# Where ScalarE loads the exponential table again after the first feed-forward block

## The chip, the cores and the metric

The kernel runs on the 8 cores of one Trainium2 chip. Each core works on two of the 16 samples and the cores exchange nothing. The metric is the device time of the slowest core in microseconds (us). The engines are named as in the profile: PE is TensorE, DVE VectorE, ACT ScalarE, POOL GpSimd, SP the engine that issues the loads.

## The reference, cut to what matters

Each sample has 128 rows of 256 numbers. It goes through self-attention with 16 heads, cross-attention with 16 heads, and then twice through a block of local attention (8 heads of width 64) and a gated feed-forward layer. Cut to the second part:

```python
for l in range(2):                                   # layers 0 and 1
    q, k, v = split(shift_token(x) @ wqkv[l])        # "project heads", "project values"
    q, k = l2norm(q) * qs, l2norm(k) * ks            # "squares", "sums", "key norms"
    q, k = rotary(q, k)                              # "rotate", "add keys", "add queries"
    x = x + softmax(q @ k.T * 8, mask) @ v @ wo[l]   # "exponentials": exp
    h = layernorm(shift_token(x)) @ w1[l] + b1[l]    # "first layer"
    a, g = split(h)
    x = x + (a * gelu(g)) @ w2[l] + b2[l]            # "gates": gelu; "second layer"
```

So ACT needs the exponential for both attentions and for local layer 0, gelu for feed-forward layer 0, the exponential again for local layer 1, and gelu again for feed-forward layer 1. Each of the two functions needs its own table in ACT.

## The kernel before, in words

The two samples, 0 and 1, are interleaved by hand, half a block or so apart. The text ORDER (from line 99) lists steps in one sequence for all engines, each line beginning with the sample. Every engine's program walks the same list through `follow` and issues only the steps it has a function for. A step therefore stands behind all earlier steps of the list on its own engine, and semaphores join the engines. Nothing is reordered later: each engine executes its instructions in that order.

The steps of this case, with their engines:

- "exponential table" and "gelu table" (ACT, `load_table`, line 1211) are one activation of a 128x1 column that nobody reads. The table load itself is not written in the kernel: it is inserted ahead of the first activation whose function the table that is in place lacks.
- "exponentials p g" (ACT, line 1158): four activations of 128x128 for one group of four heads, each with an accumulated row sum. They wait for the scaled row maxima (DVE, line 994). Phase 3 is local layer 1, phase 2 local layer 0.
- "project heads 1 0" and "1 1" (PE, line 830) make queries and keys of layer 1, one bank for each group of heads; "squares" (ACT, line 1191) reads the bank and frees nothing, but "rotate" (DVE, lines 1055 and 1058) waits for it. Then come "sums" (DVE, 1045 and 1048), "key norms" (POOL, 1284), "normalise keys" (DVE, 1070) and "transpose heads" (PE, 845), and ACT's "read heads" (1199).
- "transposes" (PE, 741) turn the exponentials of one group; "read transposes" is ACT's copy at 1173; "attend" is PE at 797.
- "local values" (ACT, 1195) copies the values out of a bank that "mask 3 1" (PE, 695) overwrites; the same mask waits for "read heads 1 1". "read rows" (ACT, 1121) and "transpose rows" (PE, 617) open the next layer of a sample.

In ACT's own order, the stretch around the end of feed-forward layer 0 is: sample 1 "gates 0 5" (its last gelu there), sample 0 "gelu table 1", "local values 1", "read heads 1 1", sample 1 "read rows 3", sample 0 "exponentials 3 0", sample 1 "squares 1 0" and "squares 1 1", sample 0 "exponentials 3 1", sample 1 "local values 1", sample 0 "read transposes 3 0", sample 1 "read heads 1 0".

In PE's own order, from there on: sample 0 "mask 3 0", "scores 3 0", sample 1 "transpose rows 3", sample 0 "mask 3 1", "scores 3 1", sample 1 "project heads 1 0", "project heads 1 1", sample 0 "transposes 3 0", sample 1 "project values 1", sample 0 "transposes 3 1", sample 1 "transpose heads 1 0", sample 0 "attend 3 0".

The last lines of ORDER have a further "exponential table 1" of sample 0, which is not touched.

Of the kernel before, what the change touches and what calls it, by code (L numbers as in the profile page):

```python
# [96 lines left out]


ORDER = """
0: exponential table 0, statistics 0  # L100
1: exponential table 1
0: deviations 0, normalise 0, own pairs, transpose rows 0, warming 1, read rows 0, project self keys
1: statistics 0
0: project self queries, masks
1: deviations 0
# [227 lines left out]
0: normalise keys 1 1  # L333
1: second layer 0 4
0: query norms 1 1
1: second layer 0 5
0: transpose heads 1 1, local values 1
1: last sum 0
0: mask 3 0, read heads 1 1, scores 3 0
# [1074 lines left out]
```

## Time and profile before

| | before |
|---|---|
| time, median of 3 runs | 145.57 us (145.42 to 145.95) |
| time of the profiled execution | 144.9 us |
| its span, slowest core | 142.9 us (cores: 142.0 to 142.9) |
| PE busy | 131.2 us, 92% |
| DVE busy | 90.9 us, 64% |
| ACT busy | 79.2 us, 55% |
| POOL busy | 46.1 us, 32% |
| granted TensorE clock | 1.0 of full speed on every core |

The span runs from the first to the last instruction of a core, and the profiled execution's own time is 2.0 us longer than its longest span. Busy time is summed over all instructions of an engine; PE's ends are modelled, so it can look busy somewhat longer than it is.

### The profile page before, as it was taken

Reading aid. Unit: us, or ns where it says so; the run is one execution under the profiler, and the core shown is the slowest. Engines: PE = TensorE matmul, PEld = TensorE weight load, DVE = VectorE, ACT = ScalarE, POOL = GpSimd, SP = SyncE. Lnnn points to the kernel's source line nnn. Section 1 sums busy time; section 2 is a strip of 40 time slices with the busy share of each in tenths; the row PEclk is TensorE's granted clock in tenths of the full one; section 3 lists DMA queues with packets and bytes.
Section 4 is the critical chain, followed back from the end, with each engine's and each line's share of the span. In section 5 each row is a group of like instructions: output and inputs, shape, how many; then the busy total and the mean of one; then the engine's idle time right before and its main releaser. Section 6 shows DMA issues by size and latency. Waiting matters only on the chain.

```text
span 142.9 us, 3557 instructions; the slowest of 8 cores (142.0 to 142.9 us)
## 1 busy us (share of the span) xinstructions
PE 131.2 (92%) x984; PEld 102.7 (72%) x984; DVE 90.9 (64%) x240; ACT 79.2 (55%) x297; POOL 46.1 (32%) x85
## 2 busy tenths in 40 slices
PE   5969998998799899998999999999997898999991
PEld 4666866976666586856676999996783576899990
DVE  0324889887998749988536463289429954754251
ACT  2212899932999424468986231443499378531361
POOL 7110000205930214866824210029305733450000
PEclk9999999999999999999999999999999999999999
DMA  2899942399600000000059995000000000000002
GB/s 61 174 307 341 268 92 62 129 226 303 197 5 5 2 5 0 0 0 0 5 143 318 253 297 189 0 2 0 5 0 0 0 7 0 0 0 0 5 0 73
DMA packets 7585, 12.41 MB, mean 87 GB/s; under 512 B 2364, under 2 KB 6672, under 8 KB 7056
## 3 DMA queue, kind: packets, MB, share of 16 engines
q1 hardware_dynamic: 7136, 12.06, 29.8%
q8 instruction: 9, 0.15, 0.5%
q10 hardware_dynamic: 432, 0.13, 0.4%
q14 instruction: 8, 0.07, 0.2%
HBM read 11.93 MB, written 0.26 MB: 85 GB/s over the span
## 4 chain that ended last, share of the span: by engine, by line
PE 69%; DVE 7%; ACT 5%; issue 5%; DMA 5%; POOL 4%; SPq 2%; DVEq 0%; ACTq 0%; POOLq 0%
PE pair L871 14%; PE pair L830 12%; PE pair L880 7%; PE pair L815 6%; DMA w_self<-in_w_self 5%; ACT probs L1158 4%; PE pair L744 3%; POOL rots_sin L1277 2%; PE pair L732 2%; PE pair L845 2%; PE pair L631 2%; PE pair L797 2%; PE pair L785 2%; PE pair L624 2%; PE pair L741 2%
## 5 line engine op out<-in xcount | busy, mean ns | idle before, releaser
L1158 ACT ACTIVATE probs<-pair,negmax 128x128 f32<-128x128 f32 x64 | 23.2, 437 | 6.3 <-DVE negmax L987 6.3
L830 PE MATMUL pair<-w_qkv,xL 128*128 128x256 f32 (+1 forms) x80 | 22.3, 423 | 0.0
L871 PE MATMUL pair<-hT,w 128*128 128x128 f32 (+1 forms) x176 | 22.0, 275 | 0.0
L871 PEld LDWEIGHTS pair<-hT,w 128*128 128x128 f32 (+1 forms) x176 | 21.4, 190 | 0.7 <-issue 0.2
L1284 POOL TENSOR_TENSOR rn<-ss,minus_half 128x4 f32<-128x4 f32 x16 | 16.6, 1042 | 13.8 <-DVE ss L1048 13.8
L1208 ACT ACTIVATE gate<-pair,b 128x128 f32<-128x128 f32 (+1 forms) x24 | 8.7, 368 | 16.1 <-PE pair L871 16.0
L830 PEld LDWEIGHTS pair<-w_qkv,xL 128*128 128x128 f32 x80 | 14.6, 190 | 4.0 <-issue 2.4
L1158 ACT ACTIVATION_READ_ACCUMULATOR probs<-pair,negmax 128x1 f32 x64 | 17.2, 277 | 0.0
L1239 POOL COPY share<-rec 128x128 f32<-128x128 f32 (+1 forms) x16 | 5.5, 344 | 30.9 <-DVE rec L1001 30.9
L1158 ACT ACTIVATE probs<-pair,negmax,rn 128x128 f32<-128x128 f32 x32 | 14.3, 467 | 0.1
L1087 DVE SCALAR_TENSOR_TENSOR heads_T<-pair,b,gate 128x128 f32<-128x128 f32 x20 | 6.9, 349 | 10.6 <-ACT gate L1208 10.6
L987 DVE TENSOR_REDUCE negmax<-pair 128x4 f32<-128x512 f32 x16 | 10.5, 680 | 2.2 <-PE pair L720 2.0
L1231 POOL TENSOR_TENSOR rstd<-vare,minus_half 128x1 f32<-128x1 f32 x10 | 5.5, 553 | 18.0 <-DVE vare L921 18.0
L880 PE MATMUL pair<-w,heads_T 128*128 128x256 f32 x40 | 10.8, 380 | 0.0
L1008 DVE COPY pT<-pair 128x512 f32<-128x512 f32 (+1 forms) x16 | 9.3, 610 | 0.6 <-PE pair L748 0.3
L1191 ACT ACTIVATE sq<-pair 128x512 f32<-128x512 f32 x8 | 4.8, 600 | 7.9 <-PE pair L830 7.8
L1289 POOL TENSOR_TENSOR wide<-wide 128x256 f32<-128x256 f32 x8 | 5.9, 735 | 9.6 <-DVE wide L1058 9.5
L815 PE MATMUL pair<-wo_loc,oT 128*128 128x256 f32 x32 | 8.5, 393 | 0.2
L1055 DVE TENSOR_TENSOR wide<-pair,rots 128x512 f32<-128x512 f32 x8 | 5.5, 686 | 4.6 <-ACT sq L1191 4.5
L1179 ACT COPY scale<-pair 128x128 f32<-128x128 f32 (+1 forms) x16 | 5.7, 359 | 4.6 <-PE pair L765 2.7
L1199 ACT COPY heads_T<-pair 128x512 f32<-128x512 f32 x8 | 4.7, 586 | 6.5 <-PE pair L845 6.5
L1015 DVE TENSOR_TENSOR oT<-pair,scale 128x128 f32<-128x128 f32 (+1 forms) x16 | 5.7, 353 | 3.7 <-ACT scale L1179 3.2
(124 smaller groups left out, 260.4 us busy)
## 6 DMA issues: line engine op xcount, KB each, us to landing
w_qkv<-in_w_qkv SPq DMA_DIRECT2D x2, 1536.0 KB, 10.5
w<-in_w SPq DMA_DIRECT2D x2, 1386.0 KB, 11.9
w<-in_w SPq DMA_DIRECT2D x2, 640.0 KB
wo_loc<-in_wo_loc SPq DMA_DIRECT2D x2, 512.0 KB, 7.4
w_self<-in_w_self SPq DMA_DIRECT2D x3, 256.0 KB, 5.6
w_cross<-in_w_cross SPq DMA_DIRECT2D x1, 768.0 KB, 7.3
X<-in_x SPq DMA_DIRECT2D x2, 128.0 KB, 4.2
C<-in_ctx SPq DMA_DIRECT2D x2, 128.0 KB, 6.3
```

What stands on the lines that cost most here:

```text
L815: last = pe.matmul(m.B[PROJ_BANK[phase]][:, 0:D], m.oT[:, t, :], w[:, t, :], start=t == 0 and phase != CROSS, stop=t == tiles - 1)
L830: last = pe.matmul(bank[:, at:at + width], m.xL[:, k, :], w_qkv[l][:, k, col:col + width], start=k == 0, stop=k == KT - 1)
L871: last = pe.matmul(bank[0:n, at:at + P], w_1[l][:, k, col:col + n], m.hT[:, k, :], start=k == 0, stop=k == KT - 1)
L880: last = pe.matmul(m.B[2][:, 0:D], m.hid[f], w_2[l][:, f, :], start=f == 0, stop=f == FT - 1)
L987: dve.tensor_reduce(m.negmax[j][:], m.B[j].rearrange("p (h c) -> p h c", h=QUAD), AX.X, ALU.max, negate=True).then_inc(m.s_negmax_ready, 1)
L1008: dve.tensor_copy(m.pT[j][:, 0:heads].rearrange("p h c -> p (h c)"), m.B[bank][:, 0:heads * P]).then_inc(read, 1)
L1015: dve.tensor_tensor(m.oT[:].rearrange("p t c -> p (t c)")[:, at:at + n], m.B[OUT_BANK[phase][g]][:, 0:n], m.scale[:, at:at + n], ALU.mult) ...
L1087: dve.scalar_tensor_tensor(m.hid[f][0:nf, :], bank[0:nf, 0:P], b_1[0:nf, l, 0, f:f + 1], m.gate[f % 3][0:nf, :], ALU.add, ALU.mult).then_i ...
L1158: last = act.activation(m.probs[j][:, h, :], block, ACT.Exp, scale=scale, bias=m.negmax[j][:, h:h + 1], accum_out=m.rsum[:, at:at + 1])
L1208: act.activation(m.gate[f % 3][0:nf, :], bank[rows, at:at + P], ACT.Gelu, bias=b_1[rows, l, 1, f:f + 1]).then_inc(m.s_gate_ready, 1)
L1284: pool.tensor_tensor(m.rn[:, g, w], m.ss[:, g, w], minus_half[:, 0:QUAD], ALU.pow).then_inc((m.s_rq_ready, m.s_rk_ready)[w], 1)
L1289: pool.tensor_tensor(m.ra[g][:, 0:HALF], m.ra[g][:, 0:HALF], m.rb[g][:, 0:HALF], ALU.add).then_inc(m.s_q_ready, 1)
```

## The change

The front of ORDER loses one step, "exponential table 1" of sample 1, and the line that held it is merged; the order of all other steps there is the same. The step is put in again, for the same sample and with the same number, behind "second layer 0 5" of sample 1. In ACT's order that is behind "gates 0 5" of sample 1 and "gelu table 1" of sample 0, and ahead of "local values 1" of sample 0. PE, DVE, POOL and SP have no function for this step, so their instructions are the same in number and order.

```diff
 ORDER = """
-0: exponential table 0, statistics 0
-1: exponential table 1
-0: deviations 0, normalise 0, own pairs, transpose rows 0, warming 1, read rows 0, project self keys
+0: exponential table 0, statistics 0, deviations 0, normalise 0, own pairs, transpose rows 0, warming 1, read rows 0
+0: project self keys
 1: statistics 0
...
 1: second layer 0 4
 0: query norms 1 1
-1: second layer 0 5
+1: second layer 0 5, exponential table 1
 0: transpose heads 1 1, local values 1
 1: last sum 0
```

## Rows read from the trace of the kernel before

**Rows 1.** Spans of the cores: us from first to last instruction, granted clock.

```profile
core 5: 142.9 us, clock 1.000
```

**Rows 2.** The page, chain that ended last: shares of the span by engine.

```profile
PE 69%; DVE 7%; ACT 5%; issue 5%; DMA 5%; POOL 4%; SPq 2%; DVEq 0%; ACTq 0%; POOLq 0%
```

**Rows 3.** Timeline of ACT, 99 to 110: start us, duration us, instruction, idle before.

```profile
99.41 0.20 ACT L1213 ACTIVATE spare<-warm 128x1 f32<-128x1 f32 x1
100.13 0.58 ACT L1195 COPY Vl<-pair 128x512 f32<-128x512 f32 x1 [0.52 <-PE pair L830]
101.43 0.58 ACT L1199 COPY heads_T<-pair 128x512 f32<-128x512 f32 x1 [0.71 <-PE pair L845]
...
103.43 1.28 ACT L1158 ACT_TABLE_LOAD   x1 [0.33 <-DVE negmax L994]
104.72 0.46 ACT L1158 ACTIVATE probs<-pair,negmax,rn 128x128 f32<-128x128 f32 x1
...
106.48 1.30 ACT L1191 ACTIVATE sq<-pair 128x512 f32<-128x512 f32 x2
107.68 0.45 ACT L1158 ACTIVATE probs<-pair,negmax,rn 128x128 f32<-128x128 f32 x1
...
109.88 0.62 ACT L1173 COPY pT<-pair 128x512 f32<-128x512 f32 x1
```

**Rows 4.** Timeline of PE, 102 to 114.

```profile
102.41 0.38 PE L695 MATMUL pair<-mask,ident 128*128 128x256 bf16 x2
...
103.37 3.72 PE L830 MATMUL pair<-w_qkv,xL 128*128 128x256 f32 x16
106.92 0.60 PE L741 MATMUL pair<-ident,probs 128*128 128x128 f32 x4
107.36 1.88 PE L830 MATMUL pair<-w_qkv,xL 128*128 128x512 f32 x4
109.68 0.63 PE L741 MATMUL pair<-ident,probs 128*128 128x128 f32 x4 [0.44 <-ACT probs L1158]
111.25 0.63 PE L845 MATMUL pair<-ident,wide 128*128 128x128 f32 x4 [0.94 <-DVE wide L1070]
...
113.99 0.63 PE L845 MATMUL pair<-ident,wide 128*128 128x128 f32 x4 [0.16 <-DVE wide L1070]
```

**Rows 5.** Timeline of all engines, 99 to 112, of it DVE and POOL.

```profile
107.18 0.69 DVE L1055 TENSOR_TENSOR wide<-pair,rots 128x512 f32<-128x512 f32 x1 [2.60 <-ACT sq L1191]
...
109.51 2.04 POOL L1284 TENSOR_TENSOR rn<-ss,minus_half 128x4 f32<-128x4 f32 x2 [0.17 <-DVE ss L1048]
...
110.68 0.42 DVE L1070 TENSOR_TENSOR wide<-wide,rn 128x256 f32<-128x256 f32 x1
```

**Rows 6.** Timeline of PE on core 0, a core of the other die.

```profile
110.70 0.63 PE L845 MATMUL pair<-ident,wide 128*128 128x128 f32 x4 [0.94 <-DVE wide L1070]
```

**Rows 7.** Timeline of ACT, 0 to 22.

```profile
3.82 0.30 ACT L1213 ACTIVATE spare<-warm 128x1 f32<-128x1 f32 x2
6.68 0.37 ACT L1117 COPY xT<-pair 128x256 f32<-128x256 f32 x1 [2.57 <-PE pair L617]
```

**Rows 8.** Line 1213 by operation: duration min/median/max in ns, first and last start.

```profile
L1213 ACT ACT_TABLE_LOAD  x4: 1283/1283/1283, 2.5 to 138.3; - x4
```

**Rows 9.** Timeline of ACT, 76 to 79.

```profile
77.34 1.28 ACT L1213 ACT_TABLE_LOAD   x1
78.64 0.20 ACT L1213 ACTIVATE spare<-warm 128x1 f32<-128x1 f32 x1
```

**Rows 10.** Timeline of PE, 50 to 62 and 90 to 95: other head projections.

```profile
51.36 3.62 PE L830 MATMUL pair<-w_qkv,xL 128*128 128x256 f32 x16
...
90.28 1.90 PE L830 MATMUL pair<-w_qkv,xL 128*128 128x256 f32 x8
```

**Rows 11.** Timeline of ACT, 50 to 62 and 66 to 116: the squares behind them.

```profile
53.35 0.60 ACT L1191 ACTIVATE sq<-pair 128x512 f32<-128x512 f32 x1 [2.65 <-PE pair L830]
...
92.56 0.60 ACT L1191 ACTIVATE sq<-pair 128x512 f32<-128x512 f32 x1 [1.65 <-PE pair L830]
```

## The prediction

> **What bounds the kernel now.** I read the spans of the cores first. The slowest core, of which the trace is told, has 142.9 us [rows 1]; the profiled execution took 144.9 us, so 2.0 us lie around the span. Next the page: the chain of work that ended last is PE for 69% of the span and ACT for only 5% [rows 2]. PE is 92% busy, so moving work on ACT can be worth something only where PE stands idle for it, directly or through a third engine. The third view is ACT's timeline around the place of the change, which shows where the table is now loaded; the fourth is PE's timeline behind it, which shows PE's holes there. The reader is to see two things. ACT loads the exponential table at 103.43, in front of sample 0's exponentials 3 0, after their row maxima have come, and this takes until 104.72 [rows 3]. And PE, which is dense until 109.24 (107.36 + 1.88), has three holes soon after: 0.44 us at 109.68, 0.94 us at 111.25 and 0.16 us at 113.99 [rows 4]. The last two end with DVE's normalised keys of sample 1. Core 0 shows the same 0.94 us at its own time [rows 6], so what is worked out for core 5 is worth the same on all.
>
> **From the load to the holes.** Behind the exponentials ACT has the two squares of sample 1, the pair that starts at 106.48 [rows 3]. DVE stood idle 2.60 us for the first of them and starts to rotate at 107.18 [rows 5]. From there DVE and POOL run nearly gapless: rotate (two instructions), sums, the norms on POOL from 109.51, normalise keys from 110.68 to 110.68 + 0.42 = 111.10 [rows 5]; PE's transpose of the heads starts 0.15 us later, at 111.25 [rows 4]. So a part of the 1.28 us load sits on the path to that hole. The question is how much of it comes back.
>
> **The front.** The removed step is the second of two dummy activations at 3.82, together 0.30 us, and ACT then waits 2.57 us for PE until 6.68 [rows 7]. It takes away about 0.10 us (0.30 less the 0.20 of one alone, rows 3) that lies wholly in this wait: worth nothing. No load goes there, since the first of the two has loaded the table. No other engine and no DMA queue gets or loses an instruction, and their orders stay.
>
> **The load in its new place.** It comes behind the dummy gelu activation, 99.41 to 99.61 [rows 3]. At 77.34 the load took 1.28 us and the dummy behind it started at 78.64, 0.02 us after its end [rows 9], and all four loads of that line took 1283 ns [rows 8]. So the new load ends near 99.62 + 1.28 = 100.90 and the dummy starts at 100.92; a dummy holds the next one up by about 0.10 us, as above. Local values can start at 101.02 in place of 100.13, 0.89 us late. Queued behind them is the copy of heads 1 1, which had 0.71 us of idle time ahead of it. A 512-wide copy lets the next one go about 0.46 us after its own start (in rows 3 the copies' durations of 0.58 to 0.62 less an overlap of some 0.12, an estimate from the squares: a pair of 0.60 each runs from 106.48 to 107.78 and the exponential behind it starts at 107.68, 0.10 early). The copy of heads then starts at 101.50 in place of 101.43 and ends at 102.08. Who waits: PE's mask 3 1, at 102.41 [rows 4]. With a hand-over of 0.15 us as between 111.10 and 111.25, it could start at 102.23. So the cover is 0.18 us and the cost nothing. If that cover were gone, each further 0.1 us would push PE, which is dense from there, by 0.1 us. Bounds: 0 and 0.1 us; I take 0. It isn't below nothing, as nothing in that stretch starts earlier.
>
> A rule speaks against this. What the row shows is 0.02 us between a load's end and the next activation [rows 9]. The Trainium skill (ScalarE: Activation LUTs, What ACT_TABLE_LOAD costs) says that a switch costs the 1283 ns and a drain of about 1380 ns beside. The trace agrees with the 1283 ns and shows no drain behind or ahead of the load at 77.34. By the page's 1.38 us the new load would overrun the cover by 1.20 us, and the outcome would be near 145.7; the rival below prices the same mechanism from rows.
>
> **The load in its old place.** Exponentials 3 0 lose the 1.29 us from 103.43 to 104.72 and end so much earlier; the squares behind them could go at 106.48 - 1.29 = 105.19. But they also need PE's project heads 1 0, the first half of the sixteen matmuls from 103.37 [rows 4]. What is late next is thus PE. In layer 0 the same matmuls began at 51.36 and the squares came at 53.35, 1.99 us later [rows 10, 11]; at another place 90.28 to 92.56, 2.28 us [rows 10, 11]. This gives 105.36 or 105.65. The sixteen take 3.55 us here until the next start (103.37 to 106.92) and as the stream is a little slower than in layer 0, I take 105.43, nearest to the first. The squares gain 106.48 - 105.43 = 1.05 us; the bounds are 0.83 (by 2.28 us) and 1.12 (by 1.99 us).
>
> The second squares need project heads 1 1, which ends on PE at about 107.09, and they don't move; so exponentials 3 1 stay at 107.68 [rows 3], and the transposes 3 1 at 109.68 with the 0.44 us hole before them [rows 4]. Nothing is gained on PE's order until there.
>
> DVE's rotate moves by 1.05 us and with it everything up to the normalised keys, on POOL too, since every instruction there waits for the one before in this chain: they end at 110.05 and PE could go at 110.20. PE is free for it when transposes 3 1 have been issued: four such transposes hold the next step off by 0.44 us (106.92 to 107.36, rows 4), so from 110.12. PE's limit for the gain is 111.25 - 110.12 = 1.13 us and the chain's is 1.05. The smaller counts: **1.05 us** at the big hole. Behind it attend 3 0 needs ACT's copy from 109.88, which doesn't move and ends at 110.50 [rows 3], while PE comes to attend about 0.56 us after 110.20: covered by some 0.1 us. The small hole of 0.16 us hangs on the same chain, which moves by the same 1.05 us, and stays; at best it closes too, if the chain gains more than PE. After it all engines go on from these points in their fixed orders, so the shift should reach the end whole.
>
> **The sum.** Front 0, new place 0, old place -1.05 us. Against the profiled execution: 144.9 - 1.05 = 143.85 us, span 141.85. Against the median of the runs shown, which is 0.67 us above the profiled one: 145.57 - 1.05 = 144.52, say 144.5 us. From both ends: gain at least 0.83 - 0.1 = 0.73, at most 1.29, so 144.3 to 144.85.
>
> **The rivals.** *Given back later.* Some wait that doesn't move takes over: the copy at 109.88 for attend 3 0, or a maximum, share or load of gelu after 116. For it: the covers are 0.1 to 0.2 us. Against it: what stays in place (exponentials 3 1 and what hangs on them) lies before 110.5, and all later steps hang on heads of sample 1. Half the gain lost would be 0.5 us: 145.0.
>
> *No gain.* Either the load stays in front of exponentials 3 0, because copies and squares between ask for another table: 145.6. Against it, squares and copies at 51 to 62 and 89 to 102 went by with no load ahead of them, those of [rows 11] among them. Or the new load costs a second 1.28 us [rows 8] at its place: the mask is then late by 1.28 - 0.18 = 1.10, project heads and squares with it, and 1.10 - 1.05 leaves +0.05: 145.6.
>
> *Slower.* The same mechanism with a higher price: a delay X beyond the load's 1.28 us, at ACT's copies ahead of mask 3 1, pushes PE by X - 0.18. The change then costs X - 0.18 - 1.05. It is a loss from X = 1.23 and over 0.5% (0.73 us) from X = 1.96. At two further loads, 2.57 us, it is +1.3: 146.9. For it speaks only that PE is dense there and the cover thin; against it the 0.02 us of [rows 9].
>
> **How the numbers follow.** The forecast 0.72; given back 0.13; no gain 0.10, of which 0.05 for the second load's price and so for the page's rule; slower 0.05. About 0.5%, 0.73 us, is what a measurement of this kernel can tell from no change. The forecast is faster by 0.72%, so within it lie a few cases under 0.5%; the given-back case straddles the bound, and I let these cancel: faster 0.71, same 0.24, slower 0.05. The range for 8 in 10 takes in the forecast's ends with the spread of the runs shown (145.42 to 145.95) and most of the given-back case: 144.0 to 145.4.
>
> **What would show it.** Right: still five loads, one now near 99.6 and none at 103.4; local values near 101.0; mask 3 1 unmoved; exponentials 3 0 start near 103.5; the first squares near 105.4 and no longer back to back with the second at 107.2; transposes 3 1 unmoved; the transpose of heads near 110.2 with no hole; the distance to the end as before. Wrong: a later mask 3 1, a hole between the load and the next activation, a larger hole behind 110.5, or a load still at 103.4.

## The result

The changed kernel took 144.44 us, median of 6 runs (143.56 to 144.69), against 145.54 us for the kernel before (6 runs, 145.02 to 145.95). The ratio is 0.9918 with an interval of 0.989 to 0.9947: 1.1 to 1.2 us faster, clear of noise. In a later session the unaltered change gave 0.9926 (0.9895 to 0.9957). The forecast was 144.5 us. Every ratio is taken within one session against the kernel before, and leaves out the few executions in a slow state, in which some cores were granted less of the clock.

The page of the kernel after, core 2 of the profiled execution, which took 144.44 us. Line numbers are one lower than before, since the change takes a line out.

```profile
span 142.7 us, 3557 instructions; the slowest of 8 cores (140.9 to 142.7 us)
PE 131.2 (92%) x984; PEld 102.2 (72%) x984; DVE 90.9 (64%) x240; ACT 79.5 (56%) x297; POOL 46.3 (32%) x85
...
L1212 ACT ACT_TABLE_LOAD x5 | 6.4, 1283 | 2.6 <-issue 2.5
```

The number of instructions and PE's busy time are what they were. The slowest core's span fell by only 0.2 us against the 142.9 of [rows 1], because the cores of one execution differ by up to 1.8 us; the front up to the last gelu of layer 0 alone scatters by that much (this gelu starts between 98.12 and 100.00 us on the eight cores). So times are compared below from an anchor that no edit here moves: the start of sample 1's last gelu of layer 0 on ACT.

ACT after, the stretch that answers to [rows 3]:

```profile
100.00 0.36 ACT L1207 ACTIVATE gate<-pair,b 42x128 f32<-42x128 f32 x1
100.39 0.20 ACT L1212 ACTIVATE spare<-warm 128x1 f32<-128x1 f32 x1
100.60 1.28 ACT L1212 ACT_TABLE_LOAD   x1
101.89 0.20 ACT L1212 ACTIVATE spare<-warm 128x1 f32<-128x1 f32 x1
102.11 0.59 ACT L1194 COPY Vl<-pair 128x512 f32<-128x512 f32 x1
102.59 0.59 ACT L1198 COPY heads_T<-pair 128x512 f32<-128x512 f32 x1
...
104.42 0.46 ACT L1157 ACTIVATE probs<-pair,negmax,rn 128x128 f32<-128x128 f32 x1 [0.35 <-DVE negmax L993]
...
106.47 0.60 ACT L1190 ACTIVATE sq<-pair 128x512 f32<-128x512 f32 x1 [0.18 <-PE pair L829]
108.20 0.60 ACT L1190 ACTIVATE sq<-pair 128x512 f32<-128x512 f32 x1 [1.13 <-PE pair L829]
108.69 0.45 ACT L1157 ACTIVATE probs<-pair,negmax,rn 128x128 f32<-128x128 f32 x1
...
110.34 0.21 ACT L1157 ACTIVATION_READ_ACCUMULATOR probs<-pair,negmax,rn 128x1 f32 x1
```

The load stands behind the gelu's dummy, the exponentials start with the row maxima, and the two squares, one behind the other before, now each wait for PE. PE after, for [rows 4]:

```profile
103.43 0.38 PE L694 MATMUL pair<-mask,ident 128*128 128x256 bf16 x2
...
104.38 3.72 PE L829 MATMUL pair<-w_qkv,xL 128*128 128x256 f32 x16
...
110.70 0.63 PE L740 MATMUL pair<-ident,probs 128*128 128x128 f32 x4 [0.44 <-ACT probs L1157]
111.24 0.63 PE L844 MATMUL pair<-ident,wide 128*128 128x128 f32 x4
...
113.98 0.63 PE L844 MATMUL pair<-ident,wide 128*128 128x128 f32 x4 [0.16 <-DVE wide L1069]
```

The hole of 0.94 us is gone and those of 0.44 and 0.16 us stayed. The table gives, for every kernel, the start of an instruction less that of the anchor in the timelines, median over the 8 cores. The last column but one is the end of DVE's last sum, the final result.

| kernel | mask 3 1 | exponentials 3 0 | squares 1 0 | transposes 3 1 | heads 1 0 transposed | heads 1 1 transposed | last sum ends | ratio of times |
|---|---|---|---|---|---|---|---|---|
| before | 3.39 | 5.70 | 7.46 | 10.66 | 12.23 | 14.97 | 41.56 | 1 |
| after | 3.43 | 4.43 | 6.47 | 10.70 | 11.24 | 13.98 | 40.56 | 0.9918 |
| front only | 3.38 | 5.70 | 7.46 | 10.66 | 12.23 | 14.96 | 41.55 | 0.998 |
| load only | 3.43 | 4.43 | 6.48 | 10.70 | 11.24 | 13.98 | 40.57 | 0.988 |
| behind values | 3.94 | 4.42 | 6.98 | 11.21 | 11.74 | 14.48 | 41.07 | 0.996 |
| three loads | 6.43 | 6.38 | 9.48 | 13.72 | 14.24 | 16.98 | 43.58 | 1.024 |
| behind rows | 3.38 | 5.49 | 7.23 | 10.66 | 12.00 | 14.74 | 41.33 | 1.002 |
| exponentials first | 3.43 | 4.42 | 6.47 | 10.10 | 11.24 | 13.98 | 40.57 | 0.996 |
| sums first | 3.43 | 4.42 | 6.47 | 10.70 | 11.51 | 14.11 | 40.69 | 0.996 |
| both first | 3.43 | 4.42 | 6.48 | 10.10 | 11.51 | 14.11 | 40.69 | 0.997 |
| keys first | 3.43 | 4.42 | 6.47 | 10.09 | 10.98 | 14.64 | 41.23 | 0.997 |
| keys on POOL | 3.43 | 4.42 | 6.47 | 10.10 | 11.41 | 15.07 | 41.66 | 1.000 |

The whole gain, 41.56 - 40.56 = 1.00 us, is there at the transpose of heads 1 1 (14.97 - 13.98 = 0.99) and reaches the end. The intervals of the ratios are of 0.2 to 1% to either side, so differences of 0.5 us and less are read from the distances, which repeat within 0.01 us (change again: 11.24, 13.97, 40.57).

### The profile page after: what moved, and what is told of

Its sections match the earlier page's. It is cut to its first block, busy times and chain, and to the rows that moved or that the text cites. A ratio compares the mean times of both kernels' runs of the same rounds, so it can differ in the third digit from the quotient of the medians.

```text
span 142.7 us, 3557 instructions; the slowest of 8 cores (140.9 to 142.7 us)
## 1 busy us (share of the span) xinstructions
PE 131.2 (92%) x984; PEld 102.2 (72%) x984; DVE 90.9 (64%) x240; ACT 79.5 (56%) x297; POOL 46.3 (32%) x85
## 4 chain that ended last, share of the span: by engine, by line
PE 63%; DVE 10%; ACT 7%; issue 7%; POOL 5%; DMA 4%; SPq 1%; DVEq 1%; ACTq 0%; POOLq 0%
PE pair L870 14%; PE pair L829 11%; PE pair L879 7%; PE pair L814 6%; ACT probs L1157 6%; DMA X<-in_x 4%; POOL rots_sin L1276 2%; PE pair L731 2%; PE pair L844 2%; PE pair L743 2%; PE pair L796 2%; PE pair L784 2%; PE pair L740 2%; DVE bn L915 2%; DVE pT L1007 2%
## 5 line engine op out<-in xcount | busy, mean ns | idle before, releaser
L1212 ACT ACT_TABLE_LOAD x5 | 6.4, 1283 | 2.6 <-issue 2.5
```

What stands on the lines that cost most here:

```text
L1212: act.activation(spare[:, at:at + 1], warm[:, 0:1], function)
```

## The experiments

**1. Which half of the change pays.** Front only takes the step out at the front and puts nothing in; load only keeps the front and adds the step.

```diff
 0: exponential table 0, statistics 0        # front only
-1: exponential table 1
...
-1: second layer 0 5                         # load only
+1: second layer 0 5, exponential table 1
```

> The second dummy at the front is removed and nothing is put in elsewhere. My theory: no change, within 0.3% of the kernel before, the table load still at exponentials 3 0 and the 0.94 us hole of PE still there. Rival (the gain comes from the front, where ACT is free earlier): 1 us less.

> The dummy at the front stays and the new one behind the first layer's last gelu is added. My theory: all of the change's gain, about -1.1 us, and PE's hole before the transpose of heads gone. Rival (front): no change.

Front only: 0.9984 (0.9946 to 1.0022), the load at its old place, and the hole too (a line of ACT's timeline and one of PE's):

```profile
104.71 1.28 ACT L1157 ACT_TABLE_LOAD   x1 [0.33 <-DVE negmax L993]
...
112.53 0.63 PE L844 MATMUL pair<-ident,wide 128*128 128x128 f32 x4 [0.93 <-DVE wide L1069]
```

Load only: 0.988 (0.9787 to 0.9974), and the distances are those of the change to 0.01 us. The front is worth nothing; the load's place is the whole gain.

**2. One copy later.** The step stands behind local values 1, everything else as changed.

```diff
-1: second layer 0 5, exponential table 1
-0: transpose heads 1 1, local values 1
+1: second layer 0 5
+0: transpose heads 1 1, local values 1, exponential table 1
```

> The new load stands one step later, behind local values 1. My theory: the copy of heads 1 1 then comes 0.8 us later than before, which is beyond the cover of mask 3 1 (0.18 us by my working), so PE slips there by about 0.6 us; exponentials 3 0 still start with the row maxima. Squares 1 0 gain only 0.4 us, and the kernel gains 0.4 us in place of 1.0. Rival (the place does not matter as long as the load is ahead of exponentials 3 0, since ACT is idle enough): -1.1 us as with the change.

The ratio is 0.9959 (0.992 to 0.9999). The copy of heads 1 1 now starts at 103.86 and ends at 104.43, and PE waits for it. ACT's timeline of this kernel:

```profile
102.46 1.28 ACT L1212 ACT_TABLE_LOAD   x1
103.86 0.57 ACT L1198 COPY heads_T<-pair 128x512 f32<-128x512 f32 x1
```

And PE's, with the hole in front of mask 3 1:

```profile
104.68 0.38 PE L694 MATMUL pair<-mask,ident 128*128 128x256 bf16 x2 [0.39 <-ACT heads_T L1198]
```

The mask slips by 0.55 us, the squares gain 0.48 in place of 0.99, and the end 0.49. The exponentials 3 0 start as early as with the change (4.42), so it is not enough that the load is ahead of them: what counts is when PE's head projection has fed the squares. At the change's place ACT has both idle stretches, 0.52 and 0.71 us, between the load and the copy that the mask waits for; at this place it has only the second [rows 3].

**3. A load only just ahead.** The step stands directly ahead of exponentials 3 0 and so need not wait for the row maxima.

```diff
-0: scores 3 1, exponentials 3 0
+0: scores 3 1, exponential table 1, exponentials 3 0
```

> The new load stands directly ahead of exponentials 3 0, behind read rows 3, so that it need not wait for the row maxima. My theory: it starts at once behind the copies of rows, 0.33 us earlier than before, exponentials 3 0 start 0.2 us earlier (its dummy stands between), and PE's hole of 0.94 us shrinks by 0.2 us; mask 3 1 does not move. Time -0.2 us. Rival (any load that does not wait for the maxima is free): the whole 1.0 us.

Exponentials 0.21 us earlier, squares 0.23, both transposes of heads 0.23, the end 0.23; the mask unmoved. The hole has shrunk from 0.94 to 0.72 us (a line of PE's timeline):

```profile
111.24 0.63 PE L844 MATMUL pair<-ident,wide 128*128 128x128 f32 x4 [0.72 <-DVE wide L1069]
```

The ratio of times, 1.002 (0.9986 to 1.0055), can't tell 0.23 us from nothing and confirms nothing by itself. Together with the change this says that the chain from exponentials 3 0 over squares, DVE and POOL to PE's hole passed the 0.23 us and the 0.99 us on undiminished.

**4. The price of a load.** Three dummies at the new place, exponential, gelu, exponential (the further two write columns of their own).

```diff
-1: second layer 0 5, exponential table 1
+1: second layer 0 5, exponential table 1, more gelu, more exponential
```

> At the new place stand three dummies, exponential, gelu, exponential, so three table loads in a row. My theory: each further load costs 1.28 us and its dummy 0.2 us, 2.97 us together; mask 3 1 is late by 2.9 us, and the kernel is slower than with the change by 2.9 us, than before by 1.9 us (147.4 us). Rival (a hidden drain of 1.38 us with each load): holes of 1.38 us beside the loads, and 2.8 us more, slower than before by 4.6 us.

ACT's timeline:

```profile
100.59 1.28 ACT L1212 ACT_TABLE_LOAD   x1
101.88 0.20 ACT L1212 ACTIVATE spare<-warm 128x1 f32<-128x1 f32 x1
102.09 1.28 ACT L1219 ACT_TABLE_LOAD   x1
103.38 0.20 ACT L1219 ACTIVATE spare<-warm 128x1 f32<-128x1 f32 x1
103.59 1.28 ACT L1220 ACT_TABLE_LOAD   x1
104.89 0.20 ACT L1220 ACTIVATE spare<-warm 128x1 f32<-128x1 f32 x1
105.10 0.59 ACT L1194 COPY Vl<-pair 128x512 f32<-128x512 f32 x1
```

A load with its dummy takes 1.50 us, with 0.01 us between them. For this kernel that settles the rule weighed in the prediction. The Trainium skill (ScalarE: Activation LUTs, What ACT_TABLE_LOAD costs) puts a drain of about 1380 ns beside the load at every switch to another table set; the trace has its 1283 ns at all three loads and a drain at none. The mask waits 2.88 us on PE and comes 3.0 us later than with the change; so does the last sum of the median core (43.58 against 40.56), which is 2.02 us later than before, 0.1 us over the expectation. The ratio of times was 1.0236 (1.0165 to 1.0307), 3.4 us, more than these 2 us. That belongs to a second thing, told at the end.

**5. What holds the gain at 1.0 us.** In the kernel after, DVE's keys 1 0 end at 110.67 + 0.43 = 111.10, so PE could start at 111.25 by the 0.15 us of the prediction, and it does start at 111.24. PE's row shows no idle time before it, because the transposes 3 1 from 110.70 are modelled as busy until 111.33. Two limits lie close together here, the chain over DVE and POOL, and PE's own order. Three kernels were made to take them one by one:

```diff
-1: squares 1 1, project values 1, sums 1 0, add queries 1 0    # exponentials first
-0: exponentials 3 1
+0: exponentials 3 1
+1: squares 1 1, project values 1, sums 1 0, add queries 1 0
...
-1: project heads 1 1, squares 1 0, rotate 1 0                  # sums first
+1: project heads 1 1, squares 1 0, sums 1 0, key norms 1 0, rotate 1 0
```

> The changed kernel with exponentials 3 1 ahead of squares 1 1 on ACT. My theory: transposes 3 1 no longer wait 0.44 us on PE, but the transpose of heads 1 0 behind them then waits for the normalised keys, which are ready at the same time as PE is now; the hole of 0.44 us moves one step on and the time stays that of the changed kernel (0.992 of before) within 0.1 us. Rival (PE's order alone held the gain to 1.0 us): 0.44 us less than the changed kernel.

> The changed kernel with sums 1 0 and key norms 1 0 ahead of rotate 1 0 on DVE and POOL. My theory: the normalised keys 1 0 are ready 0.9 us earlier, but PE issues their transpose only behind transposes 3 1, so that the hole of 0.44 us stays; only the 0.16 us hole at the transpose of heads 1 1 can close. 0 to 0.16 us less than the changed kernel. Rival (the chain over DVE and POOL alone held the gain): up to 0.9 us less.

> Both of these edits together, on top of the change. If the two limits, PE's order and the chain over DVE and POOL, meet at the same point, only both together pay: the holes of 0.44 and 0.16 us close, 0.6 us less than the changed kernel, about 143.8 us against 145.5 before. Rival (something further holds that point): no more than the better of the two alone.

Exponentials first came out as my theory said. PE has no hole before transposes 3 1, which come 0.60 us earlier, and one of 0.54 behind them instead, in PE's timeline:

```profile
109.62 0.60 PE L740 MATMUL pair<-ident,probs 128*128 128x128 f32 x4
110.76 0.63 PE L844 MATMUL pair<-ident,wide 128*128 128x128 f32 x4 [0.54 <-DVE wide L1069]
```

Both transposes of heads and the end stay where they were, to 0.01 us. Its ratio, 0.9956 (0.9929 to 0.9982), overlaps that of the change. So the keys alone hold the transpose of heads 1 0 at 11.24. Where PE's own limit lies in the kernel after can be read on one core of three loads, core 3, whose keys were early: they ended at 113.97 + 0.42 = 114.39, and the step behind transposes 3 1 started 0.46 us after them, at 114.93. The two rows of PE and, last, the one of DVE:

```profile
114.47 0.63 PE L740 MATMUL pair<-ident,probs 128*128 128x128 f32 x4 [0.45 <-ACT probs L1157]
114.93 0.60 PE L844 MATMUL pair<-ident,wide 128*128 128x128 f32 x4
...
113.97 0.42 DVE L1069 TENSOR_TENSOR wide<-wide,rn 128x256 f32<-128x256 f32 x1
```

By this, PE was free for the transpose of heads at 110.70 + 0.46 = 111.16 in the kernel after, 0.08 us before the keys let it start.

Sums first missed: the keys were not ready earlier but 0.27 us later (11.51 against 11.24). Both first, of which I had expected 0.6 us less than the change, ended at the same 11.51 and with the last sum 0.13 us later than the change. DVE's timeline in the kernel after:

```profile
107.17 0.69 DVE L1054 TENSOR_TENSOR wide<-pair,rots 128x512 f32<-128x512 f32 x1 [1.57 <-ACT sq L1190]
107.78 0.68 DVE L1057 TENSOR_TENSOR wide<-pair,rots_sin 128x512 f32<-128x512 f32 x1
108.38 0.68 DVE L1044 TENSOR_REDUCE ss<-sq 128x8 f32<-128x512 f32 x1
...
110.67 0.43 DVE L1069 TENSOR_TENSOR wide<-wide,rn 128x256 f32<-128x256 f32 x1
```

And in sums first:

```profile
107.38 0.69 DVE L1044 TENSOR_REDUCE ss<-sq 128x8 f32<-128x512 f32 x1 [1.58 <-ACT sq L1190]
...
108.34 0.69 DVE L1054 TENSOR_TENSOR wide<-pair,rots 128x512 f32<-128x512 f32 x1
108.95 0.68 DVE L1057 TENSOR_TENSOR wide<-pair,rots_sin 128x512 f32<-128x512 f32 x1
109.74 0.43 DVE L1062 TENSOR_TENSOR wide<-wide 128x256 f32<-128x256 f32 x1
110.08 0.68 DVE L1044 TENSOR_REDUCE ss<-sq 128x8 f32<-128x512 f32 x1
...
111.14 0.42 DVE L1069 TENSOR_TENSOR wide<-wide,rn 128x256 f32<-128x256 f32 x1
```

From the first squares to the keys DVE works without a gap in both (111.10 - 107.17 = 3.93 us, and 111.56 - 107.38 = 4.18 us), so earlier norms on POOL don't help it: in sums first POOL's norm for these keys had ended at 108.48 + 1.01 = 109.49, and DVE came to the keys only at 111.14.

```profile
108.48 1.01 POOL L1283 TENSOR_TENSOR rn<-ss,minus_half 128x4 f32<-128x4 f32 x1 [6.23 <-DVE ss L1047]
```

Worse, two instructions of which the second needs the first's result now stand next to each other: behind line 1057 the next starts after 0.79 us (108.95 to 109.74), where an independent one starts after 0.60 (107.78 to 108.38). I had counted POOL's norms as the bound and overlooked that DVE's own queue is one.

**6. DVE's order and load.** Two kernels on top of both first:

```diff
-1: add keys 1 0, sums 1 1, local values 1                       # keys first
+1: add keys 1 0, normalise keys 1 0, sums 1 1, local values 1
...
-1: normalise keys 1 0
...
+KEYS_ON_POOL = ((1, 1, 0),)                                     # keys on POOL
+    pool.tensor_tensor(m.ra[g][:, HALF:], m.ra[g][:, HALF:], m.rb[g][:, HALF:], ALU.add)
```

> As e8_both_first, and normalise keys 1 0 now stands ahead of sums 1 1 and row sums 3 0 on DVE. My theory, reshaped by e8 (DVE works without a gap from the first squares on, so its own order and load hold both transposes of heads): the keys 1 0 are ready 0.8 us or more earlier, the transpose of heads 1 0 starts right behind transposes 3 1, at about 10.6 us behind the last gelu of layer 0 in place of 11.24, but DVE has the same work until normalise keys 1 1, so the transpose of heads 1 1 stays at 14.0 to 14.1 us and the time does not improve on the changed kernel. Rival (the order alone was at fault in e8): the transpose of heads 1 1 is 0.6 us earlier too and the kernel 0.6 us faster than the changed one.

> As e9_keys_first, and the addition of the keys' two rotated parts, for sample 1, layer 1 and the first group of heads alone, goes from DVE (0.42 us) to POOL (0.73 us), ahead of POOL's own addition for the queries. My theory (DVE's load is the bound): the transpose of heads 1 1 comes up to 0.35 us earlier than in e9_keys_first, 13.7 us behind the last gelu. Rival (POOL's norms are the bound there): no earlier, or later by what POOL has more.

> The changed kernel, unaltered, on the same chip as the two others: 0.992 of the kernel before.

Keys first brought the transpose of heads 1 0 to 10.98, 0.26 us earlier than the change and not the 0.6 expected, and the transpose of heads 1 1 to 14.64, 0.66 us later. Keys on POOL made it worse still: 11.41 and 15.07, and a last sum 1.1 us later than with the change, which is all of its gain. The expected 0.35 us did not come. In keys first the normalisation starts 0.60 us behind the addition that it needs and takes 0.69 us beside a POOL instruction, and in keys on POOL it waits 1.04 us for POOL. DVE and POOL in keys first:

```profile
109.17 0.42 DVE L1061 TENSOR_TENSOR wide<-wide 128x256 f32<-128x256 f32 x1
109.21 0.97 POOL L1287 TENSOR_TENSOR wide<-wide 128x256 f32<-128x256 f32 x1 [0.28 <-DVE wide L1056]
109.77 0.69 DVE L1068 TENSOR_TENSOR wide<-wide,rn 128x256 f32<-128x256 f32 x1 [0.17 <-DVE wide L1061]
```

The same instruction of DVE in keys on POOL:

```profile
110.26 0.79 DVE L1071 TENSOR_TENSOR wide<-wide,rn 128x256 f32<-128x256 f32 x1 [1.04 <-POOL wide L1291]
...
110.05 0.72 POOL L1295 TENSOR_TENSOR wide<-wide 128x256 f32<-128x256 f32 x1
```

So DVE's queue holds this stretch: its order is shown to count, by the orders tried, of which that of the changed kernel is the best; that its amount of work counts is read from its gapless row. The direct test, less work on DVE with no wait put in its place, has not been made: the move to POOL traded load for a wait. Letting the rotation start as soon as PE has filled the bank, and not behind the squares, was not tried: DVE and ACT would then read the same PSUM bank with no order between them, and no run here shows what that does. No version here beat the change.

## Why the prediction was right

**The front** was put at nothing; front only shows 0.01 us at the end. Held.

**The new place** was put at nothing, with a cover of 0.18 us. The load came out as stated (0.02 us from load to dummy became 0.01). Two terms were mis-sized. The copy behind the dummy starts 0.02 us after its end, not 0.10 before it, so local values were 2.11 us behind the anchor and not the 2.00 or so of my sum. (In behind values the copy does start 0.09 us before the dummy's end, at 103.86 for a dummy of 103.75 to 103.95; why it doesn't in the kernel after stays open.) And I took the hand-over to the mask as the 0.15 us from DVE's keys to PE, where this one takes 0.25 us: 104.43 to 104.68 in behind values, 106.17 to 106.42 in three loads. The cover was therefore gone: the copy of heads ended at 102.59 + 0.59 = 103.18, the mask came 0.25 us behind it at 103.43, and that is 0.04 us later than before (3.43 against 3.39). The range had 0.1 us for it. The term was off by 0.22 us against a stated cover of 0.18, so that it cost so little was luck.

**The old place.** Exponentials 3 0 gained 5.70 - 4.43 = 1.27 us. The squares were held by PE's head projection, as said: 2.09 us from its first matmul to the squares (104.38 to 106.47) where I had taken 2.06. With the mask's slip, the squares gained 0.99 us against 1.05.

**The hole.** I had PE's limit at 1.13 us and the chain's at 1.05, and took the chain's. That was right: the chain's came out at 0.99, and exponentials first shows that it alone held PE. PE's limit was 12.23 - (10.70 + 0.46) = 1.07 us, since the transposes slipped by 0.04 and hold the next step off by 0.46 us, not 0.44, when they have waited themselves. The two holes that were to stay did, and transposes 3 1 did not move but for the 0.04 us.

**To the end** the shift came whole: 0.99 at heads 1 1, 1.00 at the last sum. The rival of a gain given back is refuted for this kernel; that of a thin cover ahead of mask 3 1 was true as a mechanism (behind values, three loads), but its point of decision lies lower than my 1.23 us. On a core that keeps its clock the mask's delay passes to the end one to one, and with 105.10 - 102.11 = 2.99 us of further load the last sum was 2.02 us later than before, so the change would break even at about 0.97 us.

**The size.** 1.00 us of path against 1.05 forecast; the medians say 1.10 us, within their scatter of half a microsecond. That the new median came within 0.1 us of the 144.5 forecast is therefore in part luck; the 1.00 us is the figure that bears on the working.

## What to carry to other kernels

A table load belongs where ACT is idle and where the next thing behind it on ACT has nobody on the bounding engine waiting for it; one copy further on cost half the gain. The load hides as a whole, but what comes back is only what the next-latest input allows, here PE's head projection, which left 1.0 of 1.28 us. Before reordering behind a hole that has gone, see who else was nearly as late: here PE's own order was only 0.08 us behind DVE's chain, and moving dependent instructions next to each other made it worse.

## What the runs showed of the hardware

The half clock in three loads was not expected. In that kernel PE has the hole ahead of mask 3 1 on every core (2.88 us on core 5, 2.89 us on core 0); below are windows of core 5, three stretches (columns: PE, PEld, DVE, ACT, POOL busy with counts, granted clock, DMA share, GB/s):

```profile
core 5: us, PE busy (x) PEld busy (x) DVE busy (x) ACT busy (x) POOL busy (x), PEclk, DMA share, GB/s
103.00:106.40 3.40, 0.54 (x6) 0.21 (x3) 0.85 (x2) 3.36 (x9) 0.00 (x0) 1.00 0.00 0
106.40:108.00 1.60, 1.58 (x11) 1.17 (x11) 0.00 (x0) 1.60 (x8) 0.00 (x0) 0.61 0.00 0
108.00:110.00 2.00, 2.00 (x5) 1.64 (x6) 0.85 (x2) 0.28 (x2) 0.00 (x0) 0.50 0.00 0
```

And core 0 of the same kernel:

```profile
core 0: us, PE busy (x) PEld busy (x) DVE busy (x) ACT busy (x) POOL busy (x), PEclk, DMA share, GB/s
...
108.00:110.00 2.00, 2.00 (x13) 1.71 (x10) 0.85 (x2) 0.98 (x6) 0.00 (x0) 1.00 0.00 0
```

Core 5 was granted 0.50 of the clock, 1.2 in place of 2.4 GHz, after PE had been nearly idle, and its sixteen head matmuls took 4.83 us where they took 3.72 in the kernel after. Core 0 kept its full clock. Three of the eight cores fell, 2, 3 and 5 (mean clock 0.988): on them the last sum ended 45.26, 44.96 and 45.19 us behind the anchor, on the five others 43.57 to 43.60. The slowest core sets the time, so this accounts for the 1.4 us between the 2.0 us of the median core and the 3.4 us of the ratio. In the other three executions of this kernel six or seven cores showed a mean clock of 0.977 to 0.988. So a wait on PE can cost more than its length. In the kernel before and after, whose holes are below 1 us here, the clock was 1.0 in that stretch.

Smaller: from the end of ACT's copy of heads to PE's mask 3 1 it took 0.25 us, but this is not what ACT to PE takes in general. In the kernel after, ACT's last record of exponentials 3 1 ends at 110.34 + 0.21 = 110.55 and PE's transposes 3 1 start at 110.70, 0.15 us later, as from DVE's keys. The difference between the two steps in the program is that the transposes wait for one semaphore and the mask for two, one behind the other; that the second wait is the 0.10 us is an inference. And DVE's normalisation of the keys, 0.42 to 0.43 us alone, took 0.69 and 0.79 us where it ran beside one of POOL's 128x256 additions.
